# Edge groups of 121 partitions by 8 in place of 128 by 8 in a four-layer graph network

### What does this kernel compute?

```python
edge_index = jnp.stack([src, dst])
x = _layernorm(x + _L0_gnn_ref(x, edge_index, edge_weight, ...))       # sum of weight * x[src], over dst
x = _layernorm(x + _L1_gnn_ref(x, edge_index, edge_attr_64, ...))      # sum of relu(x[src] + edge_attr)
x = _layernorm(x + _L2_gnn_ref(x, edge_index, ...))                    # sum of x[src], batch norm
x = _layernorm(x + _L3_gnn_ref(x, edge_index, edge_type_8, ...))       # attention per edge type, 8 types
...
    msg = x[src] * edge_weight[:, None]
    agg = jax.ops.segment_sum(msg, dst, num_segments=n)
...
    e = jax.nn.leaky_relu(s[src] + d[dst], negative_slope=NEG_SLOPE)
    w = jnp.where(mask, jnp.exp(e - m[dst]), 0.0)
    alpha = w / denom[dst]
    msg = alpha[:, None] * h[src]
```

### What was edited?

A group has 121 partitions in place of 128, that is 968 edges in place of 1024. The number of groups is now rounded up to a multiple of 4: 208 in place of 196, with 201344 padded edges in place of 200704. T is 1664 in place of 1568. The one-hot tile of pass 3 keeps its width of 1024; its last 56 columns are zeroed once and no longer written per window.

```diff
-P, S = 128, 8
+P, S = 121, 8
 GE = P * S
-G = -(-E // GE)
+G = -(-E // (GE * 4)) * 4
...
             ch(vec.memset(trip_flat, 0.0))
+            ch(vec.memset(oht[:, GE:S * W], 0.0))
             dve.sem_inc(s_zero, 1)
...
-                        vec.tensor_scalar(oht[:, :], drow[:, q % 2, :], node_col[:, bass.ds(w, 1)], None,
+                        vec.tensor_scalar(oht[:, 0:GE], drow[:, q % 2, :], node_col[:, bass.ds(w, 1)], None,
                                           ALU.is_equal).then_inc(s_oh[3][0], 1)
```

### What does the profiler show before the change?

One profiled execution on the slowest core, in us unless ns is written; L12 is line 12 of the kernel. 1 busy time (PEld: TensorE's weight loads), 2 busy tenths in 40 slices (PEclk: granted clock), 3 DMA queues, 4 the chain that ended last, 5 costly groups with the idle time before them and its releaser, 6 DMA issues.

```text
span 12580.3 us, 99249 instructions
## 1 busy us (share of the span) xinstructions
PE 3624.9 (29%) x17244; PEld 2970.9 (24%) x17245; DVE 3234.1 (26%) x5805; ACT 329.6 (3%) x648; POOL 6479.1 (52%) x6716
## 2 busy tenths in 40 slices
PE   2222222242222222342222222560000000003558
PEld 2222222242222222232222222230000000002555
DVE  2111111141111111221111111322222222286554
ACT  0000000010000000000000000110000000000000
POOL 6656566525556665446666666025555555402443
PEclk6555555555555655555555555555555555556885
DMA  1111111111111111111111111132222222302220
GB/s 41 21 20 21 20 21 20 20 37 40 40 40 41 41 40 39 37 29 22 22 22 22 22 22 23 47 112 66 68 65 64 66 66 66 65 0 48 72 71 19
DMA packets 620736, 509.88 MB, mean 41 GB/s; under 512 B 405721, under 2 KB 405721, under 8 KB 620574
## 3 DMA queue, kind: packets, MB, share of 16 engines
q0 software_dynamic: 200704, 212.34, 9.2%
q1 hardware_dynamic: 391778, 239.40, 7.5%
q10 hardware_dynamic: 28224, 57.82, 1.2%
HBM read 405.06 MB, written 103.99 MB: 40 GB/s over the span
## 4 chain that ended last, share of the span: by engine, by line
another core or an unknown queue 34%; issue 20%; DVE 16%; DVEq 15%; PE 13%; ACT 1%; DMA 1%; POOL 0%; ACTq 0%; SPq 0%; POOLq 0%; PEldq 0%
PE p_sum L679 6%; DVEq L213 5%; DVE oh L931 4%; DVEq L931 2%; DVE oh L945 2%; DVEq L209 1%; PE p_a L777 1%; DVEq L926 1%; DVEq L1193 1%; DVEq L1189 1%; DVE sel L1196 1%; DVE sel L1200 1%; PE p_sum L834 1%; DVE msg L1005 1%
## 5 line engine op out<-in xcount | busy, mean ns | idle before, releaser
L486 POOL DMA_INDIRECT gat<-x_d,idx x3136 | 3029.2, 966 | 2284.9 <-DMA idx<-in_src_p 1320.6
L679 PE MATMUL p_sum<-oh,msg 128*66 128x128 f32 (+1 forms) x6272 | 1406.0, 417 | 3731.1 <-DVE oh L931 1643.3
L486 POOL DMA_INDIRECT gat<-rel_d,idx x1568 | 1489.4, 950 | 1591.1 <-DMA idx<-key_d 1066.0
L679 PEld LDWEIGHTS p_sum<-oh,msg 128*66 128x66 f32 (+1 forms) x6272 | 1267.5, 227 | 3869.1 <-DVE oh L931 3010.3
L486 POOL DMA_INDIRECT gat<-in_x,idx x1568 | 1529.3, 975 | 1006.0 <-DMA idx<-in_src_p 527.1
L937 DVE TENSOR_TENSOR sum_t<-sum_t,p_sum 64x128 f32 (+1 forms) x588 | 165.0, 281 | 5278.7 <-remote 4328.2
L679 PE MATMUL p_sum<-oh,gat 128*64 128x128 f32 x3136 | 689.4, 411 | 1727.6 <-DVE oh L931 1150.3
L679 PEld LDWEIGHTS p_sum<-oh,gat 128*64 128x64 f32 x3136 | 616.9, 219 | 1799.9 <-DVE oh L931 1184.8
L931 DVE SCALAR_TENSOR_TENSOR oh<-dstf,fine_col,iota 128x512 f32<-128x512 f32 x1176 | 834.4, 748 | 489.6 <-issue 380.9
L793 PE MATMUL p_sum<-trip_s,oht 128*128 x2344 | 202.1, 238 | 2369.5 <-DVE oht L1193 1500.4
L793 PEld LDWEIGHTS p_sum<-trip_s,oht 128*128 128x128 bf16 x2344 | 168.6, 166 | 2404.5 <-issue 2404.5
(11 more groups left out here) (240 smaller groups left out, 3060.4 us busy)
## 6 DMA issues: line engine op xcount, KB each, us to landing
he_d<-gat ACTq DMA_DIRECT2D x196, 288.0 KB
gat<-he_d SPq DMA_DIRECT2D x196, 288.0 KB, 2.8
ea<-in_edge_attr SPq DMA_DIRECT2D x196, 256.0 KB
gat<-x_d,idx POOLq DMA_INDIRECT x3136
drow<-dst_d SPq DMA_DIRECT2D x196, 256.0 KB
rel_d<-sum_t SPq DMA_DIRECT2D x14, 2016.0 KB, 6.4
gat<-in_x,idx POOLq DMA_INDIRECT x1568
gat<-rel_d,idx POOLq DMA_INDIRECT x1568
```

Of the source, the lines that this page charges most:

```text
L486: nc.gpsimd.indirect_dma_start(out=gat[:, q, s, 0:width], out_offset=None, in_=table, in_offset=bass.IndirectOffsetOnAxis(ap=idx[:, q, s:s ...
L679: ins = nc.tensor.matmul(p_sum[0:width, 0, 0:W], lhs(q, s), oh[:, 0, s, :], start=(s == 0), stop=(s == S - 1))
```

### What were the times without the change?

| | |
|---|---|
| time, median of 3 runs | 12595.56 us (12582.1 to 12599.69) |
| the profiled execution's own time | 12582.06 us |
| its span | 12580.3 us |
| GpSimd busy | 6479.1 us, 52% |
| TensorE busy, weight loads | 3624.9 us, 2970.9 us |
| VectorE busy | 3234.1 us, 26% |
| ScalarE busy | 329.6 us, 3% |
| DMA, mean over the span | 41 GB/s |
| granted TensorE clock, mean | 0.567 |

### Faster or slower?

Change in run time: +3.3%.

The changed kernel takes 13002.71 us (median of 8 runs, 12966.07 to 13020.02) against 12584.96 us (median of 8), a ratio of 1.033 with a 95% interval of 1.0314 to 1.0346. It is 418 us slower. The profiled execution has a span of 13000.6 us.

A forecast was written before the change was run, and what follows sets the result against it. It took GpSimd's gather slots, 7840 us, plus about 2185 us of waits to set the four gather passes. 6.1% more groups gave 13270 us; part of a 340 us saving from shorter gathers made it 13150 us, range 11900 to 13400.

The forecast's parts named there:

- The count makes the gather passes 614 us: Four gather passes, last aggregation, attention scan: 12 more groups on 196 add 614, 36 and an estimated 25 us, giving 13270 us.
- the stretch read ahead of time: Last aggregation: taken as 588 us from the profile, expected to grow by 36 us.
- a gather's time falls with its rows: GpSimd's row gathers: 0.944 us each falls by 0.05 us over 6656 gathers, 340 us back, 12930 us; part taken.
- The rhythm holds: Gather passes: GpSimd runs some three groups ahead, then stands 10.5 us for indices; about 2185 us are waits.
- The strongest way to end faster: Gather passes: 121 rows spread otherwise over DMA engines free VectorE's wait; about 10950 us, or near 12000; faster 0.33.
- VectorE's unnamed wait: Before its add into sum_t, VectorE sits 20.6 us on something the profile doesn't name.

### Why was the prediction near, and which steps failed?

The forecast was 13150 us (11900 to 13400), slower with a chance of 0.63. The time was 13002.71 us, 3.3% above the kernel before. The main cause of the slowdown is the count of groups: 208 in place of 196 with everything else as before takes 5.85% more. The 121-row gathers give part of it back: with 128-row gathers put back into the changed kernel it takes 6.2% more than the kernel before, so their shape is worth 1.0616 - 1.033 = 0.029 of the time, about 360 us (320 us against the run with the count alone).

- *The count makes the gather passes 614 us, the last aggregation 36 us and the scan 25 us longer, 13270 us in all.* Right in kind, a little small: the count alone gave 1.0585, which is 736 us on 12585 us. In the changed kernel the last aggregation grew by 47 us (811 to 858; the stretch read ahead of time had been cut too short), and the part with the scan, from the last gather to the start of the last aggregation, by 55 us (523 to 579).
- *If a gather's time falls with its rows, 340 us come back; a part of that was taken.* This step failed. The gather became longer, 944 to 1022 ns. In the kernel before with gathers cut to 112 and 88 rows, one took 933 and 982 ns. In the trace's DMA records a 128-row gather of 256-byte rows makes 16 packets of 2048 bytes and 16 of 4; one of 121 rows makes 11 of 2816, five of 44 and 16 of 4. A packet holds 8, 7, 8 and 11 rows at 128, 112, 88 and 121 rows: the longest gather is that with the most rows per packet, and the rows in all don't set the order. The Trainium skill (DMA: Bandwidth & Descriptors, "Why a DMA increments its semaphore by 16 and not by 1") says that the data goes to as many engines as the largest divisor up to 16 of the row count; by that rule 121 rows use 11 engines, and these packets agree.
- *The rhythm holds: GpSimd issues gathers for three groups ahead and then stands.* This step failed too, and it made up for the one before it. The slot, the time from the start of one gather to the start of the next, rose from 1.249 to 1.327 us, which over 6656 gathers is 520 us more. But GpSimd's stops (pauses between two gathers over 3 us longer than a slot) in the first three passes fell from 59, 58 and 59 to 40, 44 and 36. Between the profile of the kernel with the count alone changed and that of the changed kernel the time outside the slots fell by about 940 us (2445 to 1506); an estimated 80 us of that is the chip, on which the kernel before took 0.6% longer.
- *The strongest way to end faster was contention that another spread over the DMA engines sets free.* Half right. VectorE's unnamed wait is a wait for TensorE's semaphore, whose update arrives late while gathers are issued: 17 us after the matmuls in one case and 5.9 us on average in the first three passes, at most 2.0 us in the stage without gathers. The 121 rows did shorten it, to 5.3 us on average, but the spread isn't needed for that. With 128 rows on all engines and a slot lengthened to 1.308 us by a memset, the kernel took 0.9867 times the time before, about as much as with 121-row gathers in the kernel before (0.9885). With 88 rows on 11 engines and a slot of 1.287 us it took 1.0027; there the average wait fell only to 5.8 us, and pass 3 grew. Breaks of 0.6 to 3 us between groups, at an unchanged slot, gave 0.9589.

The profiles show that this wait makes the difference in the first three passes: the time per group less the average wait is 6.8 to 6.9 us in all nine of them, whatever the slot. The wait was 5.9 us before and with the count alone, 6.0 us with 128-row gathers put back and with 112 rows, 5.8 with 88 rows, 5.7 with the longer slot, 5.6 with 121-row gathers in the kernel before, 5.3 in the changed kernel and 5.2 with the breaks. From the count alone to the changed kernel it fell by 0.6 us in 624 groups, about 380 of the 405 us by which those passes are shorter in its profile.

The share of stops, too, follows how densely gathers are issued. In the first three passes they are 30 to 33% of the groups at a slot of 1.238 to 1.249 us, 27% at 1.287, 23% at 1.308, and 19 to 22% at 1.327 to 1.331; with the breaks between groups they are 16%.

That the forecast came within 1.2% is in part luck. It had the count 61 us too low, and of the 340 us that shorter gathers were to give back it took 120. Those 340 us did not come, and 320 to 360 us of another origin did.

Open stays what holds TensorE's update back inside the chip; only when it is late, and that less dense issuing helps, has been shown. A gather's issue and the transfer of its rows go together in all runs, so they don't tell which of the two does it. Open too is why pass 3 gained nothing: in the kernel before with gathers cut to 121 rows, which fill only a part of the 128-partition buffer, it grew by 114 us, with 88 rows by 172 us, of which longer slots are 129 and 60 us; in the changed kernel its time per group stayed (13.00 to 13.06 us).

### What carries over to other kernels?

Count first what a smaller tile multiplies: 6.1% more groups cost 5.85% here, and neither the gather nor the matmuls of a group became cheaper with 5.5% fewer partitions (944 to 1022 ns a gather; 16 matmuls kept TensorE busy for 3.6 us before and after). An engine that runs ahead and then stops has time to spare, and here its density also delayed its own consumers: a short break between groups brought 4.1%, while the longer gathers of the change merely paid back part of what the extra groups cost. Where a wait has no named releaser, compare the end of the work that should release it with the start of the waiter, in a stage with the suspected traffic and in one without.

### What did the runs show of the hardware?

- In the passes in which GpSimd issues gathers (before the change, the first three), VectorE's add came 5.9 us after TensorE's last matmul on average, and 17 us after it in a case where gathers were issued back to back, because the semaphore update was recorded late; in the pass without gathers it came after 0.86 us on average and 2.0 us at most. The DMA engines were not full: before the change the gathers' queue took 9.2% of 16 engines' time over the span, and all queues together 12 to 18% in the first three passes.
- An indirect gather of 256-byte rows on GpSimd took a median of 944 ns for 128 rows, 933 for 112, 982 for 88 and 1022 to 1026 for 121: fewer rows can take longer.
- A memset of one element (92 ns) between two gathers lengthened the slot from 1.249 to 1.252 us only, as it fits into the 0.30 us between them.
